# A third tile-output buffer, interleaved 2 KB stores, and a new written-out order in a two-layer MoE kernel

## The chip, the cores and the metric

The kernel runs on one core of one Trainium2 chip. The metric is the device time of one execution in microseconds (us). TensorE is called PE in the rows, VectorE DVE, ScalarE ACT, GpSimd POOL and SyncE SP; SP issues all plain DMAs of this kernel after its first instructions, POOL issues the indirect ones.

## What is computed

4096 tokens of 256 values pass two layers, each with a residual. Cut to what matters:

```python
# layer 1: adapter linear, then top-2 of 8 experts plus a shared expert
h = x @ W.T + lora(x, A[idx], Bm[idx], scalings[idx])
top_scores, sel = top_k(sigmoid(h @ gate_w.T), 2)
routed = sum over k of silu((h * s_k) @ w1[e].T) * ((h * s_k) @ w3[e].T) @ w2[e].T, with e = sel[:, k]
x = x + routed + silu(h @ ws1.T) * (h @ ws3.T) @ ws2.T
# layer 2: per-batch 32x32 mixing, Hadamard transform, int8 activations, ternary weights
y = einsum('bct,bcd->bdt', x, cw[cond])
u = square(relu(hbitlinear(y, w_up)))        # 256 -> 512
x = x + hbitlinear(u, w_down)                # 512 -> 256
# weight_quant: clip(round(w / mean(|w|)), -1, 1) * mean(|w|)
```

## The kernel before, in words

**Order.** Every piece of work is a small function that is registered with `at(engine, name, key, fn)`. The n-th use of a name gets the n-th number of its list in the table `TIME` (lines 56 to 335), and each engine runs its functions in the order of these numbers. So `TIME` is no timing of the chip, but a written-out order of the five instruction streams; an engine that waits in one function holds all that follow. In the text, a function and its count in that list are written as `xt` 0 or `load_tile` 13.

**Front part.** Eight blocks of 512 tokens. `load_xT` (773) brings a block in transposed, `load_x` (764) brings the residual into X1; `x_hi`/`x_lo`, `xa`, `xam`, `xa_hi`/`xa_lo` prepare it in pieces of fp32r high and low parts; `h0w` (841) and `h0` (851) make the hidden rows and the gate logits, `ht_out` (864) copies them to SBUF. `s_up`, `s_silu`, `s_times3`, `s_h_hi`/`s_h_lo`, `s_down`, `s_out` are the shared expert, twice a block. The start also folds gate and shared weights (`fold_*`, `shared_*`).

**Routing.** Five groups of blocks (1, 1, 2, 2, 2). A chain of small VectorE operations (`logits`, `nonzero`, `sigmoid`, `top1`, `top2`), a few matmuls (`rank`, 1043) and `place` (1065 to 1082) give each token a row in an expert-sorted buffer `hs` in DRAM; POOL then writes the rows with indirect DMAs (`scatter`, 1096; 64 in all, two for each tile of 128 tokens). Tables of which 128-row tiles belong to which expert are `first_*`, `count`, `jumps`, `last_tables`; `home` (1198 to 1208) says for each token where its two results will lie.

**Expert tiles.** 71 tiles of 128 rows in 36 pairs; 25 tiles (13 pairs, the last of one tile) come from the first four blocks, 46 (23 pairs) from the rest. For a pair: `load_tile` (1304) into one of four XIN buffers, `scol` (1328), `xt` (transpose, 1338), `xt_hi` (1351), `xt_lo` (1356), `up` (1371), `silu` (1385), `times3` (1392), `ht` (1403), `h_hi` (1410), `h_lo` (1415), `down` (1425), `y_out` (1434, PSUM to the buffer YS) and `y_put` (1441, YS to a DRAM tensor `ys`). YS has two buffers: `y_out` of pair r waits until the store of pair r-2 has landed. A pair is stored tile after tile, each partition in two runs of 1 KB. The first seven pairs of the second phase are stored twice, into both DRAM tensors.

**Collect and layer 2.** `collect` and `collect2` (1469, POOL, 64 indirect DMAs) add each token's two expert rows to X1. The first one of each half waits for `home` of that half and for the stores of all pairs that it may read (`puts_done`, 1446). Layer 2 is done in 16 blocks of 256 tokens (`mix` 1535, `had1`, `round1`, `turn1`, `wide`, `relu`, `square`, `had2`, `round2`, `turn2`, `narrow`, `finish`, `store`); `load_bd` (1522) brings the mixing matrices of two blocks into a buffer that `clear_bd` (1477, POOL) has cleared, for which it waits for the `x_lo` of the last block.

**Layer-2 weights.** `load_wq` (558) loads them over the front rows, `weight_sums` (718) reduces both, `weight_total` sums over partitions, and `ternary` (731 to 748) is one function with eleven VectorE operations: the scales, then three operations for each of the two weights. The first consumers are in block 0 of layer 2.

**SP's order around the change** is, by its numbers: `load_xT` 0 (block 1), `load_x` 0 to 3, `load_expert` 0 to 4, ..., `load_xT` 6, `load_bd` 0 and 1, `load_tile` 0 to 7, `y_put` 0, ..., `y_put` 6, `load_wq`, `load_tile` 13 and 14, `y_put` 7.

```python
            def load_tile(e):
                if i == 0:
                    for b in range(ENDS[p - 1] if p else 0, ENDS[p]):
                        scattered(e, b)
```

## Time and profile before

| | us |
|---|---|
| three runs: median (lowest to highest) | 415.29 (414.65 to 417.42) |
| the profiled execution, its own time | 416.46 |
| its span, first to last instruction | 414.5 |
| mean granted TensorE clock | 0.923 of full speed |
| PE matmul busy | 342.8 (83%) |
| DVE busy | 267.6 (65%) |
| ACT busy | 231.1 (56%) |
| POOL busy | 168.2 (41%) |

Times inside the kernel are counted from the first instruction. A busy PE is not one at its peak, since matmuls are pipelined and their ends are modelled. What an engine waited for is inferred from semaphore events; "issue" and "remote" are waits that the profile could put down to nothing.

### The profile page before, as it was taken

Reading aid. Unit: us, or ns where it says so; the run is one execution under the profiler, and the core shown is the slowest. Engines: PE = TensorE matmul, PEld = TensorE weight load, DVE = VectorE, ACT = ScalarE, POOL = GpSimd, SP = SyncE. Lnnn points to the kernel's source line nnn. Section 1 sums busy time; section 2 is a strip of 40 time slices with the busy share of each in tenths; the row PEclk is TensorE's granted clock in tenths of the full one; section 3 lists DMA queues with packets and bytes.
Section 4 is the critical chain, followed back from the end, with each engine's and each line's share of the span. In section 5 each row is a group of like instructions: output and inputs, shape, how many; then the busy total and the mean of one; then the engine's idle time right before and its main releaser. Section 6 shows DMA issues by size and latency. Waiting matters only on the chain.

```text
span 414.5 us, 8760 instructions
## 1 busy us (share of the span) xinstructions
PE 342.8 (83%) x2564; PEld 318.6 (77%) x2564; DVE 267.6 (65%) x750; ACT 231.1 (56%) x535; POOL 168.2 (41%) x147
## 2 busy tenths in 40 slices
PE   7899878853995377079979999799998999889995
PEld 7799767853994377079968999799987798779884
DVE  2589626923782055169566555389686898899784
ACT  4466213212322052156536787489796878898864
POOL 1100554373017605710000007788874888884000
PEclk9999969976798869589969999899999999999998
DMA  7994623221026325351654988976785755656013
GB/s 200 379 371 148 219 80 117 88 107 65 2 53 200 128 80 196 132 162 47 214 172 121 289 258 216 205 131 116 127 183 124 123 74 75 106 94 127 27 51 101
DMA packets 53947, 59.15 MB, mean 143 GB/s; under 512 B 9872, under 2 KB 47888, under 8 KB 53904
## 3 DMA queue, kind: packets, MB, share of 16 engines
q1 hardware_dynamic: 40896, 40.94, 31.5%
q0 software_dynamic: 12432, 17.57, 21.0%
q8 instruction: 23, 0.38, 0.4%
q14 instruction: 20, 0.16, 0.1%
q10 hardware_dynamic: 576, 0.10, 0.1%
HBM read 33.00 MB, written 25.59 MB: 141 GB/s over the span
## 4 chain that ended last, share of the span: by engine, by line
PE 47%; issue 19%; POOL 9%; DMA 6%; another core or an unknown queue 5%; ACT 5%; DVE 5%; SPq 3%; ACTq 1%; DVEq 0%; POOLq 0%
PE UP L1371 11%; PE DN L1425 5%; POOL X L1469 5%; POOL hs L1096 4%; PE TR L1338 4%; PE UP L900 3%; PE AUX L841 3%; DMA XR<-in_xT 2%; PE UP L905 2%; PE AUX L851 2%; DMA ys<-YS 2%; PE DN L937 2%; DMA XIN<-hs 2%; PE HT L1403 1%
## 5 line engine op out<-in xcount | busy, mean ns | idle before, releaser
L1469 POOL DMA_INDIRECT X<-ys,POSY x64 | 102.8, 1607 | 98.5 <-DMA ys<-YS 71.5
L1096 POOL DMA_INDIRECT hs<-ZF,POS x64 | 62.1, 970 | 81.2 <-DVE POS L1082 63.2
L1371 PE MATMUL UP<-WH,XSH 128*128 x142 | 46.0, 324 | 0.7 <-DVE T L1392 0.4
L1356 DVE TENSOR_TENSOR XSL<-TR,XSH 128x512 fp32r<-128x512 f32 (+1 forms) x36 | 24.5, 680 | 33.7 <-ACT XSH L1351 19.2
L1338 PE MATMUL TR<-CON,XIN 128*128 128x128 f32 x142 | 23.8, 294 | 22.8 <-issue 20.4
L1371 PE MATMUL UP<-WH,XSL 128*128 x142 | 42.6, 300 | 0.0
L1371 PE MATMUL UP<-WL,XSH 128*128 x142 | 42.6, 300 | 0.0
L1338 PEld LDWEIGHTS TR<-CON,XIN 128*128 128x128 f32 x142 | 17.4, 150 | 24.6 <-issue 24.1
L841 PE MATMUL AUX<-WH,ZR 128*128 128x264 f32 x128 | 27.9, 310 | 9.4 <-issue 5.6
L1392 DVE SCALAR_TENSOR_TENSOR T<-UP,SCOL,T 128x128 f32<-128x128 f32 x71 | 21.5, 345 | 21.6 <-ACT T L1385 19.5
L1385 ACT ACTIVATE T<-UP,SCOL 128x128 f32<-128x128 f32 x71 | 22.3, 369 | 21.0 <-PE UP L1371 12.7
L1371 PEld LDWEIGHTS UP<-WH,XSH 128*128 128x128 f32 x142 | 29.9, 211 | 1.5 <-issue 1.3
L1351 ACT ACTIVATE XSH<-TR 128x512 fp32r<-128x512 f32 (+1 forms) x36 | 21.1, 586 | 17.4 <-remote 13.9
L841 PEld LDWEIGHTS AUX<-WH,ZR 128*128 128x128 f32 x128 | 22.1, 208 | 11.2 <-issue 9.0
L1371 PEld LDWEIGHTS UP<-WH,XSL 128*128 128x128 f32 x142 | 29.8, 210 | 0.0
L1371 PEld LDWEIGHTS UP<-WL,XSH 128*128 128x128 f32 x142 | 29.6, 208 | 0.0
L864 ACT ACTIVATE ZF<-AUX 128x264 f32<-128x264 f32 x32 | 12.1, 388 | 29.9 <-PE AUX L851 16.2
L1434 ACT ACTIVATE YS<-DN 128x512 f32<-128x512 f32 (+1 forms) x36 | 21.4, 594 | 11.8 <-PE DN L1425 4.6
L1425 PE MATMUL DN<-WH,HH 128*128 x71 | 22.9, 323 | 3.3 <-ACT YS L1434 3.3
L900 PE MATMUL UP<-ZR,WH 128*128 128x256 f32 x128 | 25.4, 292 | 0.0
L851 PE MATMUL AUX<-WH,ZR 128*128 128x264 f32 x64 | 14.9, 323 | 9.6 <-remote 4.9
L900 PEld LDWEIGHTS UP<-ZR,WH 128*128 128x128 f32 x128 | 20.7, 198 | 0.1
(279 smaller groups left out, 1012.3 us busy)
## 6 DMA issues: line engine op xcount, KB each, us to landing
ys<-YS SPq DMA_DIRECT2D x42, 256.0 KB
XIN<-hs SPq DMA_DIRECT2D x71, 132.0 KB
X<-in_x SPq DMA_DIRECT2D x8, 512.0 KB, 9.1
out<-X SPq DMA_DIRECT2D x16, 256.0 KB, 2.1
X<-in_WE SPq DMA_DIRECT2D x8, 384.0 KB, 8.9
ZF<-in_xT SPq DMA_DIRECT2D x4, 512.0 KB, 5.1
XR<-in_xT SPq DMA_DIRECT2D x4, 512.0 KB
hs<-ZERO SPq DMA_DIRECT2D x8, 132.0 KB
```

The lines of the kernel that those rows point to most:

```text
L841: mm = e.matmul(AUX[t % 2][:, 0:PITCH], xx[:, k, tok], w[:, c], start=(n == 0), stop=False, skip_group_check=True)
L851: mm = e.matmul(AUX[t % 2][:, 0:PITCH], xx[:, tok], w[:, c], start=False, stop=(n == 2), skip_group_check=True)
L900: mm = e.matmul(UP[s % 2][:, i * 256:i * 256 + 256], w[:, c:c + P], xx[:, k, tk], start=(n == 0), stop=False)
L1096: e.indirect_dma_start(hs, bass.IndirectOffsetOnAxis(ap=POS[:, k, t0 + t:t0 + t + 1], axis=0), HT[:, slot + t, :], None).then_inc(s_st[b % ...
L1338: mm = e.transpose(TR[:, k * 256 + c * P:k * 256 + (c + 1) * P], XIN[:, r % NX, c, k * P:(k + 1) * P], IDENT)
L1356: e.tensor_tensor(XSL[:, r % 2, :, 0:n], trv, XSH[:, r % 2, :, 0:n].bitcast(F32), ALU.subtract)\
L1371: mm = e.matmul(UP[s % 2][:, c * 256:c * 256 + 256], v[:, r % 2, k, c * P:(c + 1) * P], w[:, cols], start=(n == 0), stop=(n == 5))
L1385: ins = e.activation(tv[:, c, :], upv[:, c, 0, :], ACT.Silu, scale=SCOL[:, r % 3, c:c + 1])
L1392: ins = e.scalar_tensor_tensor(out=tv[:, c, :], in0=upv[:, c, 1, :], scalar=SCOL[:, r % 3, c:c + 1], in1=tv[:, c, :], op0=ALU.mult, op1=AL ...
L1425: mm = e.matmul(DN[:, c * D:(c + 1) * D], hh[:, s % 3, c * P:(c + 1) * P], w[:, cols], start=(j == 0), stop=(j == 2))
L1434: e.activation(YS[:, r % 2, 0:tiles, :], DN[:, 0:tiles * D].rearrange("p (c d) -> p c d", c=tiles), ACT.Copy).then_inc(S["ye"], 1)
L1469: e.indirect_dma_start(X1[:, tt, :], None, ys[p], bass.IndirectOffsetOnAxis(ap=POSY[:, k, tt:tt + 1], axis=0), compute_op=ALU.add).then_in ...
```

## The change

There are four parts.

1. YS has three buffers (`NY = 3`) in place of two, with one more semaphore; `y_out` of pair r waits for the store of pair r-3. The set of buffers that layer 2 later takes from YS is cut to the first two.
2. A pair is stored as one run of 2 KB for each partition (rows 2q and 2q+1 of a 256-row slot), so the DRAM row of a result changes: `home` maps a row to its new place with seven more small operations in each half. A pair of a single tile is stored with both columns, so that one store is 256 KB in place of 128.
3. `ternary` is cut into single functions: the two sums, four for the scales, and six for the rounding, each with its own place in the order.
4. All of `TIME` is new. On SP, `load_bd` 0 and 1 come after `load_tile` 4 in place of ahead of `load_tile` 0; `load_x` 0 and 1 come ahead of `load_xT` 0, and the first experts ahead of `load_x` 2 and 3; `y_put` 7 comes ahead of `load_wq`, and `load_tile` 13 to 16 follow it. On PE, the order was `xa` 7, `s_down` 9, `h0w` 28, `rank` 3, `h0w` 29, `h0` 28, `s_down` 10, `h0w` 30, `h0` 29, `s_down` 11, `h0` 30, `h0w` 31, `xt` 0, `h0` 31, `xt` 1, `up` 0, `xt` 2, `up` 1; it becomes `rank` 3, `h0w` 28, `xa` 7, `h0w` 29, `s_down` 9, `xt` 0, `s_down` 10, `h0` 28 and 29, `xt` 1, `up` 0, `h0w` 30 and 31, `s_down` 11, `ht` 0, `h0` 30, `xt` 2, `h0` 31, `up` 1, `xt` 3, `up` 2. `down` 7 comes ahead of `xt` 12. On ACT, `fold_hi` comes ahead of `x_hi` 1 in place of behind it. On DVE, `fold_lo` comes ahead of `x_lo` 1, and `x_lo` 7 behind the last `top2` step of group 3; the second `home` ends behind `xt_lo` 12 in place of 11; the weight sums come behind `times3` of pairs 15 and 16 in place of ahead of `xt_lo` 13, and the rounding is spread over pairs 20 and on.

The diff, its tables and repeats cut:

```diff
 TIME = {
...
-    "weight_sums": [140.3194],
...
-    "ternary": [143.3874],
...
+    "weight_sums": [155.1700, 157.9480],
...
+    "ternary": [168.3530, 171.4650, 174.8710, 177.6490, 180.7620, 183.1340],
...
-    "load_bd": [85.8898, 87.8098, 197.3063, 220.6661, 241.3842, 245.4578, 266.5993, 274.0965],
...
+    "load_bd": [92.2905, 94.2105, 195.1750, 217.5290, 236.4120, 242.3840, 251.2130, 274.1380],
...
 NX = 4
+NY = 3
...
         ys = [nc.dram_tensor(f"ys{i}", (n * P, D), F32, kind="Internal").ap()
-              for i, n in enumerate((TILES[0] + 2 * CARRIED[0], TILES[1]))]
+              for i, n in enumerate((2 * PAIRS[0] + 2 * CARRIED[0], 2 * PAIRS[1]))]
...
-        YS = sb("YS", [P, 2, 2, D])
+        YS = sb("YS", [P, NY, 2, D])
...
-        s_y = [sem(f"p_y{i}") for i in range(2)]
+        s_y = [sem(f"p_y{i}") for i in range(NY)]
...
+        def weight_mean(e):
             e.wait_ge(S["wtot"], 1)
             e.tensor_scalar(SW[:, 2:4], AUX[0][:, 0:2], 1.0 / (D * HID), EPS, ALU.mult, ALU.max).then_inc(S["sw"], 1)
...
-            n = 0
-            for raw, q, c in ((WUR, WU, 4), (WDR, WD, 5)):
-                e.tensor_scalar(raw, raw, SW[:, c:c + 1], MAGIC, ALU.mult, ALU.add).then_inc(S["wt"], 1)
-                e.wait_ge(S["wt"], n + 1)
-                e.tensor_scalar(raw, raw, MAGIC, 1.0, ALU.subtract, ALU.min).then_inc(S["wt"], 1)
-                e.wait_ge(S["wt"], n + 2)
-                e.tensor_scalar(q[:, :, :], raw, -1.0, None, ALU.max).then_inc(S["wt"], 1)
-                n += 3
-        at("vector", "ternary", 0, ternary)
...
+        def ternary_scale(e, raw, c):
+            e.wait_ge(S["sw"], 2)
+            e.tensor_scalar(raw, raw, SW[:, c:c + 1], MAGIC, ALU.mult, ALU.add).then_inc(S["wt"], 1)
+
+        def ternary_round(e, raw, n):
+            e.wait_ge(S["wt"], n)
+            e.tensor_scalar(raw, raw, MAGIC, 1.0, ALU.subtract, ALU.min).then_inc(S["wt"], 1)
+
+        def ternary_clip(e, raw, q, n):
+            e.wait_ge(S["wt"], n)
+            e.tensor_scalar(q[:, :, :], raw, -1.0, None, ALU.max).then_inc(S["wt"], 1)
...
-                e.tensor_tensor(POSY[:, :, lo:hi], POSF[:, :, lo:hi], SUMS[:, :, 0:n], ALU.add).then_inc(S["hom"], 1)
+                sums, part = SUMS[:, :, 0:n], OVER[:, 0:2 * n].rearrange("p (k t) -> p k t", k=2)
+                e = yield e.tensor_tensor(sums, POSF[:, :, lo:hi], sums, ALU.add)
+                e = yield e.tensor_scalar(part, sums, 0.5 - P, 0.5 / P, ALU.add, ALU.mult)
+                e = yield e.tensor_scalar(part, part, MAGIC, None, ALU.add)
+                e = yield e.tensor_scalar(part, part, MAGIC, -2.0 * P, ALU.subtract, ALU.mult)
+                e = yield e.tensor_tensor(part, part, sums, ALU.add)
+                e = yield e.tensor_tensor(sums, sums, part, ALU.add)
+                e = yield e.tensor_scalar(part, part, float(P), 1.0 - 2 * P, ALU.is_ge, ALU.mult)
+                e.tensor_tensor(POSY[:, :, lo:hi], sums, part, ALU.add).then_inc(S["hom"], 1)
...
-            put = 16 * sum(len(homes(q)) for q in range(r % 2, r - 1, 2))
+            put = 16 * sum(len(homes(q)) for q in range(r % NY, r - NY + 1, NY))
...
-                if r >= 2:
-                    e.wait_ge(s_y[r % 2], put)
-                e.activation(YS[:, r % 2, 0:tiles, :], DN[:, 0:tiles * D].rearrange("p (c d) -> p c d", c=tiles),
+                if r >= NY:
+                    e.wait_ge(s_y[r % NY], put)
+                e.activation(YS[:, r % NY, 0:tiles, :], DN[:, 0:tiles * D].rearrange("p (c d) -> p c d", c=tiles),
...
-                    e.dma_start(ys[k][slot * P:slot * P + n, :].rearrange("(c q) d -> q c d", q=P), YS[:, r % 2, 0:tiles, :])\
-                     .then_inc(s_y[r % 2], 16)
+                    rows = ys[k][slot * P:(slot + 2) * P, :].rearrange("(q c) d -> q c d", q=P)
+                    e.dma_start(rows, YS[:, r % NY, :, :])\
+                     .then_inc(s_y[r % NY], 16)
```

## Rows read from the trace of the kernel before

**Rows 1.** Windows: stretch, length, busy us (instructions) of PE, PEld, DVE, ACT, POOL; PEclk, DMA, GB/s

```profile
127.00:150.00 23.00, 10.21 (x51) 9.09 (x49) 6.33 (x23) 5.41 (x19) 12.28 (x13) 0.75 0.39 131
150.00:177.00 27.00, 13.91 (x120) 13.58 (x119) 10.46 (x40) 6.46 (x20) 14.39 (x15) 0.75 0.46 154
200.00:219.00 19.00, 15.30 (x100) 14.21 (x98) 11.18 (x24) 8.28 (x25) 0.00 (x0) 0.82 0.62 198
219.00:263.00 44.00, 43.02 (x358) 41.91 (x358) 25.99 (x64) 33.51 (x103) 10.88 (x7) 1.00 0.83 232
```

**Rows 2.** Timelines of POOL, SP's queue and DVE, 86 to 126: start us, us, what

```profile
97.64 0.96 POOL L1096 DMA_INDIRECT hs<-ZF,POS  x1 [0.30 <-issue]
115.68 0.95 POOL L1477 MEMSET ZF<- 128x1024 f32 x1 [17.08 <-DVE ZR L790]
123.00 0.96 POOL L1096 DMA_INDIRECT hs<-ZF,POS  x1 [6.36 <-DVE POS L1082]
...
116.72 3.67 SPq L1522 DMA_DIRECT2D ZF<-gd  x8
121.56 4.16 SPq L1304 DMA_DIRECT2D XIN<-hs  x8
...
87.50 0.24 DVE L1153 TENSOR_SCALAR ROW<-ROWF,BASE 128x32 int32<-128x32 f32 x1
```

**Rows 3.** Timeline of PE, first pairs and the later gap

```profile
126.96 0.60 PE L1338 MATMUL TR<-CON,XIN 128*128 128x128 f32 x4
131.56 0.78 PE L1338 MATMUL TR<-CON,XIN 128*128 128x128 f32 x4 [3.62 <-issue]
138.63 1.02 PE L1338 MATMUL TR<-CON,XIN 128*128 128x128 f32 x4 [3.73 <-issue]
147.01 0.69 PE L1403 MATMUL HT<-CON,T 128*128 128x128 f32 x2 [4.80 <-DVE T L1392]
...
176.66 1.09 PE L1338 MATMUL TR<-CON,XIN 128*128 128x128 f32 x4 [13.09 <-issue]
```

**Rows 4.** Timeline of ACT over the same stretch, first and last of three waits

```profile
130.09 0.60 ACT L1351 ACTIVATE XSH<-TR 128x512 fp32r<-128x512 f32 x1 [2.52 <-remote]
...
145.69 0.63 ACT L1385 ACTIVATE T<-UP,SCOL 128x128 f32<-128x128 f32 x2 [7.79 <-remote]
```

**Rows 5.** Timelines of PE, SP's queue and DVE where the second phase starts

```profile
211.55 0.57 PE L1425 MATMUL DN<-WH,HH 128*128 x1 [1.58 <-ACT YS L1434]
...
202.98 1.95 SPq L1304 DMA_DIRECT2D XIN<-hs  x4
...
215.61 0.69 DVE L748 TENSOR_SCALAR WD<-ZF 128x1024 bf16<-128x1024 f32 x1
```

**Rows 6.** Timelines of SP's queue, PE, ACT and POOL where the last pairs are stored

```profile
306.30 3.26 SPq L1441 DMA_DIRECT2D ys<-YS  x2
...
313.00 0.28 PE L1425 MATMUL DN<-WL,HH 128*128 x1
...
313.71 0.60 ACT L1434 ACTIVATE YS<-DN 128x512 f32<-128x512 f32 x1 [1.17 <-DMA ys<-YS]
...
317.25 1.55 POOL L1469 DMA_INDIRECT X<-ys,POSY  x1 [5.57 <-issue]
```

**Rows 7.** Waits of ACT for landed stores: us in total, times, longest

```profile
ACT YS L1434 <- DMA ys<-YS: 2.4, 2, 1.2
```

**Rows 8.** DMA queue in 396:399 (one store, 1 KB runs), then 27:30 (loads, longer rows)

```profile
q1 hardware_dynamic: 272, 0.26, 25.8%
...
q1 hardware_dynamic: 407, 1.18, 100.2%
```

**Rows 9.** The last, small operation of home on DVE: ns min/median/max

```profile
L1208 DVE TENSOR_TENSOR POSY<-POSF,SUMS x2: 182/185/188, 117.3 to 196.1; 128x32 int32<-128x32 f32 x2
```

**Rows 10.** Timelines of ACT and PE at the start

```profile
12.46 1.06 ACT L785 ACTIVATE ZR<-XR 128x1024 fp32r<-128x1024 f32 x1 [2.56 <-DMA XR<-in_xT]
...
15.79 0.48 PE L841 MATMUL AUX<-WH,ZR 128*128 128x264 f32 x2 [1.46 <-DVE WL L693]
```

More of the change, by code:

```diff
@@ L86 @@
-    "make_identity": [25.9753],
-    "weight_sums": [140.3194],
-    "weight_total": [142.7168],
-    "ternary": [143.3874],
-    "clear_bd": [84.7415],
-    "load_x": [2.4001, 2.8801, 3.3601, 3.8401, 33.9057, 34.3857, 34.8657, 35.3457],
-    "x_hi": [5.4267, 8.6171, 23.0947, 34.5461, 52.5760, 56.8132, 70.2973, 81.0623],
-    "x_lo": [6.4950, 10.0788, 24.1630, 35.8700, 53.6443, 57.9759, 71.6030, 83.4751],
-    "xa": [7.7587, 13.9407, 30.3751, 39.4219, 57.0619, 61.5261, 75.1159, 85.9205],
-    "xam": [9.4785, 15.5905, 32.3084, 41.7024, 60.3236, 63.3032, 76.7657, 87.5703],
@@ new lines @@
+    "load_x": [1.9201, 2.4001, 5.7601, 6.2401, 26.3175, 33.7645, 34.2445, 34.7245],
+    "x_hi": [4.4968, 11.1835, 23.0050, 33.0434, 52.5760, 56.8132, 69.5081, 83.5136],
+    "x_lo": [5.8855, 11.6508, 23.4937, 36.0498, 53.7517, 57.8482, 71.1045, 85.2977],
+    "xa": [7.0710, 18.2373, 28.9033, 38.2559, 57.0619, 60.8199, 72.9973, 87.5265],
+    "xam": [8.3598, 20.0936, 30.6802, 40.0129, 59.0152, 62.4965, 74.6555, 89.2991],
+    "xa_hi": [7.8830, 19.2681, 31.9967, 40.2266, 57.9998, 60.2322, 73.4813, 87.9087],
@@ L334 @@
+    "weight_floor": [163.9470],
+    "weight_floor2": [166.5080],
 }
@@ L1440, in y_put @@
                 for k, slot in homes(r):
-                    e.dma_start(ys[k][slot * P:slot * P + n, :].rearrange("(c q) d -> q c d", q=P), YS[:, r % 2, 0:tiles, :])\
-                     .then_inc(s_y[r % 2], 16)
+                    rows = ys[k][slot * P:(slot + 2) * P, :].rearrange("(q c) d -> q c d", q=P)
+                    e.dma_start(rows, YS[:, r % NY, :, :])\
+                     .then_inc(s_y[r % NY], 16)
             at("sync", "y_put", r + 2, y_put)
         def puts_done(e, pairs):
-            for j in range(2):
-                e.wait_ge(s_y[j], 16 * sum(len(homes(q)) for q in range(j, pairs, 2)))
+            for j in range(NY):
+                e.wait_ge(s_y[j], 16 * sum(len(homes(q)) for q in range(j, pairs, NY)))
         def plan_collect(p):
```

176 lines of the change are left out of this document (94 added, 82 removed), and 256 rows, old and new, of the table TIME.

## The prediction

> **What bounds the kernel now.** I read the page first (PE busy 83% of the span, its clock full over the last third), then the table of windows, then the chain of waits and the timelines of single engines where the windows show a hole.
>
> The windows say where time can be won [rows 1]. From 219 us on PE is filled: 43.02 busy of 44. A pair of expert tiles costs it about 2.8 us and nothing else holds it, and in layer 2 it stays near that. The holes are earlier: in 127 to 150 PE works 10.21 of 23 us and in 150 to 177 13.91 of 27, at a granted clock of 0.75, so between the two levels; in 200 to 219 15.30 of 19 at 0.82. Together 29.6 us stand there, of some 50 in the whole of the run behind the start.
>
> Two things make the first hole. One is SP's order. The last row scatter of the first four blocks goes out at 97.64, and the table of tile rows has been ready since 87.50 [rows 2], so the first tile load could go at about 101. But two `load_bd` stand ahead of it, and they wait for POOL's memset at 115.68, which itself waits for the last block's `x_lo`; their eight DMAs take 116.72 to 120.39, and the tiles go at 121.56 [rows 2]. The other is that, while POOL issues a burst of 16 scatters (123.00 is the first of one), each hand-over from PE to ACT comes late: 2.52 us before the first `xt_hi`, 7.79 before the first `silu`, with one of 5.7 between them, all put down to nothing that the profile knows [rows 4]. PE then stands 3.62, 3.73 and 4.80 us, and 13.09 in the next burst [rows 3]. I don't know the mechanism; I take the late hand-overs as given for as long as a burst runs.
>
> **The change, part by part.** The sum is made against the profiled execution, 416.46 us with a span of 414.5, so 1.96 us lie around the span and stay. That execution is 1.17 us above the median 415.29; the saving is taken from the median.
>
> *SP's order and PE's order at the first pairs.* Tile load 0 is freed of both `load_bd`: it can go at about 101, 20 us earlier. PE asks for it later than that. In the new order `xt` 0 is ahead of `h0` 28 to 30, `s_down` 10 and 11 and `h0w` 30 and 31: seven steps, some 4.0 us of matmuls, and the stop of 1.3 that stood among them. So `xt` 0 moves from 126.96 to about 121.3, and the work it jumps over is done behind it, in the time in which PE stood. The most that this can save is the 5.7 us of that shift, about half of the 12.15 us of the three stops [rows 3]. The least is a loss: the last block's `h0` 31, and with it the last group's routing and the last burst, come later, and more hand-overs may fall into the burst; the mean of the three is (2.52 + 5.7 + 7.79)/3 = 5.3 us each, so one more than before and nothing saved is -5. I take a saving of 3.0: at least one hand-over moves ahead of 123, but the blocks' own hand-overs take a place in the burst. The moved `load_bd` now wait behind tile load 4 and hold tile load 5, which needs `xt` 1 anyway; their first reader is layer 2, over 100 us later.
>
> *The start of the second phase.* Tile load 13 goes at 202.98 and PE passes over into it with a stop of 1.58 (and 1.32 ahead of it), 3.70 idle in all and a low clock [rows 1, 5]. SP now sends `y_put` 7 ahead of the weights, but `down` 7 has moved ahead of `xt` 12, so this store should be ready some 3 to 4 us earlier than it was, and the load about 1 to 2 us earlier. The eleven operations of `ternary`, of which the last and typical one takes 0.69 up to 216.30 and all some 5.0, stood in one piece ahead of DVE's work for the second pair of the new phase [rows 5]; spread over pairs 20 and on they lie where DVE is busy 25.99 of 44 us and PE is full [rows 1], so they cost nothing there. If that cover were gone they would cost 5.0 once. For all of this I take 2.0, with 0 (tile 15 must now land before `y_out` 9, so ACT may stop again) and 4.5 (all idle time and some clock) as ends.
>
> *The third buffer.* ACT waited for a landed store twice, 2.4 us together [rows 7]. The last one counts: `y_out` 35 starts at 313.71, while its matmuls were over at about 313.3 [rows 6]; so the wait costs the path 0.4, and POOL's second half of the collects, which starts at 317.25 once that store has landed [rows 6], comes 0.4 earlier, after which PE is late next. Of the other wait, in the full stretch, PE feels perhaps 0.3 to 0.5. I take 0.8, from 0 to 2.4.
>
> In the Trainium skill the page "DMA: Bandwidth & Descriptors" (Anatomy of one DMA) fits a DMA as 2.0 us plus its bytes over 436 GB/s, which makes an estimate of 2.6 us for 256 KB. The rows have the store of pair 33 issued by 309.56 and its release of `y_out` 35 at 313.71, some 4.1 us [rows 6]. By the fit, an estimate, it would have landed ahead of the matmuls and the third buffer would be worth nothing there: the sum would be 411.3.
>
> *2 KB runs.* 272 packets of nearly 1 KB take 25.8% of 3 x 16 us, 12.4, so 46 ns each or 48 ns for 1 KB; 407 packets of 2.9 KB take 48.1 us, 118 ns each or 41 ns for 1 KB [rows 8]. So a 256 KB store takes the 16 engines 0.78 us now and 0.66 to 0.78 then. 42 stores save at most 5 us of DMA time, where the share is 0.83 [rows 1] and PE does not wait for it: 0, at most 0.5 in the last store. The single-tile pair's 128 KB more are 0.4 us of DMA once, in the quiet time around 210.
>
> *home.* Seven small operations more in each half. The row nearest is the last one, 185 ns on 128x32 [rows 9]; the first half has 1.3 us more in the dense piece around 110 to 118 where the routing chain runs too. They interleave with it, so between 0 and 1.3 us on the third burst's start; in the second half DVE has idle time. I take a loss of 0.5. If the chain did not interleave it would be 2.6 for both.
>
> *The start.* `load_x` 0 and 1, 1 MB, go ahead of block 1's transposed tokens, for which ACT waited until 12.46 [rows 10]. At 1.18 MB in 3 us [rows 8] that is 2.7 us more. Against it `fold_hi` and `fold_lo` no longer stand behind that block, which frees PE's first `h0w` (15.79, after 1.46 for WL [rows 10]) about 1.2 us earlier, and the experts land earlier. PE does other work first, so I take a loss of 0.5, from -1 (a gain) to +2.7.
>
> Layer 2 and the full stretch are reordered too, with PE full: 0, give or take 1.5.
>
> Sum: -3.0 -2.0 -0.8 +0.5 +0.5 = -4.8. 415.29 - 4.8 = 410.5.
>
> **Rivals.** *The burst eats it.* The pairs start at 121.3, but the last burst and its hand-overs end when they did and PE idles the same 25.9 us in 127 to 177 [rows 1]. For it: PE stopped for 13.09 in a burst although tiles lay ready. Against it: less remains to be done behind the burst. Then -1.8 is left, 413.5.
>
> *More is won.* The whole 5.7 us in front, the whole 4.5 at the phase change, and +0.2 for the rest: 415.29 - 5.7 - 4.5 + 0.2 = 405.3. For it: three stops give 12.15 us of room [rows 3] and the phase change 3.70.
>
> *Hand-overs pile up in the burst, slower.* Place: 123 to 146. PE's new order has in that stretch `ht` 0, `xt` 2, `up` 1, `xt` 3 between the pieces of the last block, each behind an answer from ACT and DVE. Before, three hand-overs fell there. Price: 5.3 us for each more. It decides from the second one: two more are +10.6, minus the 4.8 that the rest and one saved piece give, about +5.8: 421. One more alone ends with no change (415.29 - 1.8 + 5.3 - 3.0 = 415.8). Against it: several answers can come in one wait, since ACT works off what has piled up.
>
> *It does nothing at the place it is aimed at.* If the tile load had been late for the scatters' landing and not for `load_bd`, nothing moves in front: 413.5 as in the first rival, and part of its chance.
>
> **How the numbers follow.** Forecast 410.5, chance 0.45, its own range 407 to 413. The burst eats it, 413.5: 0.25. More is won, 405.3: 0.13. One hand-over more, 415.8: 0.09. Two, 421: 0.08. A measurement of this kernel tells about 1% from no change, so faster means under 411.1: two thirds of the forecast's 0.45, all of 0.13, and a few hundredths of the first rival, 0.47. Slower, over 419.4: 0.09. The rest, 0.44, is the same. The range for 8 in 10 is 404.5 to 417.5: below it lie some 0.07, above it 0.10.
>
> **What would show it.** Right: the first tile loads issued near 101 us, ahead of the `load_bd` DMAs; `xt` 0 at 119 to 122; PE busy in 127 to 150 above 13 us; no DVE operation of over 2 us in one piece at the phase change, and the second phase's first load by 201; no wait of `y_out` for a store; POOL's second half starting 4 to 6 us before 317.25. Wrong: if the stretch of 127 to 177 again holds over 24 us of idle PE; if ACT's second `x_hi` starts after 15 us and PE's first stops after 20 us grow by over 2; or if PE's busy time per pair in the full stretch leaves 2.8 us, since then the bound is another.

## The result and the profile after

| | before | after |
|---|---|---|
| median of 10 runs each, same chip (lowest to highest), us | 416.07 (414.29 to 417.42) | 426.77 (424.80 to 429.25) |
| ratio, 95% interval | | 1.0268 [1.0234, 1.0302] |
| profiled execution: own time / span, us | 416.46 / 414.5 | 427.77 / 425.3 |
| mean granted TensorE clock | 0.923 | 0.912 |

The change makes the kernel 10.7 us slower, where 410.5 was forecast. Of the two traces the spans differ by 10.8 us; outside the span lie 2.5 us in after, where the forecast let 1.96 stay. The medians below take in slow runs, while a ratio and its interval leave out those over 1.5% above the fastest of the same kernel, so the two can differ a little. The windows of after in the stretches of [rows 1], and one more, 177 to 200:

```profile
127.00:150.00 23.00, 6.79 (x52) 6.04 (x50) 4.16 (x8) 3.40 (x13) 14.25 (x15) 0.75 0.39 125
150.00:177.00 27.00, 19.43 (x164) 18.82 (x162) 14.74 (x59) 10.88 (x32) 10.39 (x11) 0.94 0.43 143
177.00:200.00 23.00, 12.46 (x85) 12.46 (x86) 10.34 (x31) 8.27 (x27) 4.97 (x6) 0.65 0.31 98
200.00:219.00 19.00, 16.31 (x135) 15.67 (x134) 12.09 (x42) 10.68 (x35) 0.00 (x0) 1.00 0.57 185
219.00:263.00 44.00, 42.30 (x357) 41.50 (x356) 29.97 (x72) 31.83 (x99) 7.48 (x5) 1.00 0.75 227
```

PE works 6.79 us in the first stretch where it worked 10.21, and idles 23.8 us in 127 to 177 where it idled 25.9 [rows 1]; but now the hole goes on behind 177, with 10.5 of 23 us idle. The last two stretches are about as full as before.

The stops themselves, from PE's timeline (start, length, what, and in brackets the idle time ahead and who ended it):

```profile
58.45 0.78 PE L875 MATMUL AUX<-WH,ZR 128*128 128x264 f32 x2 [4.12 <-issue]
62.66 0.78 PE L875 MATMUL AUX<-WH,ZR 128*128 128x264 f32 x2 [3.21 <-remote]
...
126.72 0.60 PE L1370 MATMUL TR<-CON,XIN 128*128 128x128 f32 x4
149.62 0.69 PE L1435 MATMUL HT<-CON,T 128*128 128x128 f32 x2 [14.49 <-DVE T L1424]
187.54 0.69 PE L1435 MATMUL HT<-CON,T 128*128 128x128 f32 x2 [16.01 <-DVE T L1424]
...
379.35 2.04 PE L1568 MATMUL AUX<-ZF,X 128*128 128x128 f32 x8 [4.25 <-DMA X<-ys,POSY]
```

and ACT's, which stands between PE and these stops:

```profile
66.04 0.39 ACT L888 ACTIVATE ZF<-AUX 128x264 f32<-128x264 f32 x1 [13.02 <-issue]
...
148.30 0.62 ACT L1417 ACTIVATE T<-UP,SCOL 128x128 f32<-128x128 f32 x2 [11.93 <-remote]
186.22 0.62 ACT L1417 ACTIVATE T<-UP,SCOL 128x128 f32<-128x128 f32 x2 [15.25 <-remote]
```

PE's `up` 0 was over at 131.3. ACT read its result (`silu`, 148.30) 17 us later, and PE, with `ht` 0 next in its new order, stood for 14.49 of them. Before, the waits of ACT in this burst were 2.52 to 7.79 [rows 4] and the stops of PE 3.62 to 4.80 [rows 3]. POOL's timeline, with the first scatter, one in the middle of what is now one run of sixteen, the burst in question and two gathers of the second half:

```profile
48.31 1.01 POOL L1120 DMA_INDIRECT hs<-ZF,POS  x1 [28.28 <-DVE ZF L1057]
58.50 0.96 POOL L1120 DMA_INDIRECT hs<-ZF,POS  x1 [0.30 <-issue]
...
125.56 0.97 POOL L1120 DMA_INDIRECT hs<-ZF,POS  x1 [1.78 <-DVE POS L1106]
...
321.60 1.55 POOL L1502 DMA_INDIRECT X<-ys,POSY  x1 [6.50 <-DMA ys<-YS]
375.07 1.96 POOL L1502 DMA_INDIRECT X<-ys,POSY  x1 [0.31 <-DMA X<-ys,POSY]
```

The bursts run from 48.31, 82.87, 125.56 and 163.56 here; before from 44.23, 57.49, 78.58, 123.00 [rows 2] and 158.18. The first two groups' scatters have grown together. POOL's second half of the collects starts at 321.60, not 4 to 6 us ahead of 317.25 [rows 6] but 4.4 behind it.

Where the 10.8 us came up, read off the timelines of POOL (starts) and the ends of the spans, for this pair and for the experiments told below:

```
                     group 3's  last     last     first    last    end of  end less
                     burst      burst    scatter  gather   gather  span    last gather
before               78.58      158.18   177.14   249.63   377.68  414.5   36.8
after                82.87      163.56   182.54   254.11   383.30  425.3   42.0
parts_old_order      77.42      157.70   177.00   250.55   378.79  415.5   36.7
old_front            77.77      157.62   176.53   251.72   378.40  419.3   40.9
new_front            81.98      162.00   180.96   256.32   383.77  420.7   36.9
new_to_start         78.72      160.13   179.20   251.49   377.57  414.0   36.4
new_to_60            81.93      163.14   182.21   255.53   383.53  420.5   37.0
new_to_90            81.15      161.77   180.77   252.87   382.57  420.5   37.9
mid_new              77.71      160.56   179.58   255.87   383.40  420.0   36.6
old_to_237           77.53      158.72   177.69   250.25   375.79  416.6   40.8
old_new_collects     77.88      159.28   178.41   252.62   377.92  419.5   41.6
new_to_60_pause      78.41      159.20   178.36   251.57   378.86  415.8   36.9
after_pause          77.35      150.18   173.12   235.95   363.61  405.7   42.1
after_pause_collects 77.82      148.81   171.78   235.77   362.81  399.7   36.9
old_pause8           78.58      152.47   175.65   241.97   366.39  403.4   37.0
old_pause4           77.22      137.09   161.96   217.76   345.35  381.9   36.6
old_pause2           77.48      133.86   156.98   215.30   342.67  379.5   36.8
```

So two losses: 5.4 us have gone by the last scatter and are carried to the last gather (5.6), and 5.2 more lie behind the last gather, where nothing was expected. 4.3 of the first are there when group 3's burst starts, ahead of the stretch on which the forecast rested.

### The profile page after: what moved, and what is told of

It reads as the page before. It is cut to its first block, busy times and chain, and to the rows that moved or that the text cites. A ratio compares the mean times of both kernels' runs of the same rounds, so it can differ in the third digit from the quotient of the medians.

```text
span 425.3 us, 8775 instructions
## 1 busy us (share of the span) xinstructions
PE 339.0 (80%) x2564; PEld 316.3 (74%) x2564; DVE 269.5 (63%) x764; ACT 229.8 (54%) x535; POOL 171.0 (40%) x147
## 4 chain that ended last, share of the span: by engine, by line
PE 39%; issue 16%; another core or an unknown queue 10%; DMA 9%; DVE 9%; ACT 7%; POOL 5%; SPq 2%; ACTq 1%; DVEq 0%; POOLq 0%
PE UP L1403 6%; POOL X L1502 5%; DMA X<-ys,POSY 5%; PE AUX L865 4%; PE DN L1457 4%; PE UP L924 4%; DMA XR<-in_xT 3%; PE AUX L875 2%; PE TR L824 2%; PE TR L1370 2%; PE DN L961 2%; PE UP L929 2%; ACT YS L1466 1%; PE HT L1435 1%
## 5 line engine op out<-in xcount | busy, mean ns | idle before, releaser
L1502 POOL DMA_INDIRECT X<-ys,POSY x64 | 104.6, 1635 | 96.7 <-DMA ys<-YS 77.1
L1403 PE MATMUL UP<-WH,XSH 128*128 x142 | 43.1, 303 | 0.4 <-DVE XSL L1388 0.4
L1403 PE MATMUL UP<-WH,XSL 128*128 x142 | 40.6, 286 | 0.0
L1403 PE MATMUL UP<-WL,XSH 128*128 x142 | 40.4, 285 | 0.0
L1435 PE MATMUL HT<-CON,T 128*128 128x128 f32 x71 | 14.8, 291 | 30.8 <-DVE T L1424 30.5
L1435 PEld LDWEIGHTS HT<-CON,T 128*128 128x128 f32 x71 | 9.0, 148 | 31.6 <-DVE T L1424 31.1
L1403 PEld LDWEIGHTS UP<-WH,XSH 128*128 128x128 f32 x142 | 27.7, 195 | 0.8 <-issue 0.6
L1403 PEld LDWEIGHTS UP<-WH,XSL 128*128 128x128 f32 x142 | 27.5, 194 | 0.0
L1403 PEld LDWEIGHTS UP<-WL,XSH 128*128 128x128 f32 x142 | 27.4, 193 | 0.0
L1370 PE MATMUL TR<-CON,XIN 128*128 128x128 f32 x142 | 22.8, 285 | 3.3 <-DVE XSL L1388 1.7
## 6 DMA issues: line engine op xcount, KB each, us to landing
X<-in_WE SPq DMA_DIRECT2D x8, 384.0 KB, 10.7
```

What stands on the lines that cost most here:

```text
L1370: mm = e.transpose(TR[:, k * 256 + c * P:k * 256 + (c + 1) * P], XIN[:, r % NX, c, k * P:(k + 1) * P], IDENT)
L1403: mm = e.matmul(UP[s % 2][:, c * 256:c * 256 + 256], v[:, r % 2, k, c * P:(c + 1) * P], w[:, cols], start=(n == 0), stop=(n == 5))
L1435: mm = e.transpose(hb[:, c * P:(c + 1) * P], T[:, s % 3, c * P:(c + 1) * P], IDENT)
L1502: e.indirect_dma_start(X1[:, tt, :], None, ys[p], bass.IndirectOffsetOnAxis(ap=POSY[:, k, tt:tt + 1], axis=0), compute_op=ALU.add).then_in ...
```

## The experiments

The orders are put together from the two tables of `TIME` by a rule; the kernel files hold the numbers that it gives. Each result names the median, the median of the kernel before beside it on the same chip, and the ratio with its interval. Each row of the table above is one execution.

**The edits or the order.** `parts_old_order` has the three edits to the code and the old order, `order_alone` the reverse, but for the rounding's single operations; it has the short `home` too.

```diff
 # parts_old_order: all of the new code
-TIME = NEW
+TIME = OLD        # home's seven operations and the rounding's ten in one piece each
 # order_alone: all of the new order
-NY = 3
+NY = 2
-rows = ys[k][slot * P:(slot + 2) * P, :].rearrange("(q c) d -> q c d", q=P)
+rows = ys[k][slot * P:slot * P + n, :].rearrange("(c q) d -> q c d", q=P)
```

> All three edits to the code (third YS buffer, interleaved 2 KB stores with the seven more operations of home, the weight rounding as single operations) but every instruction in the order of before; the rounding's operations stand together where the one block stood. Theory 'order': the 10.7 us come from the new order alone, the edits are worth -1 to +1, so 415 to 417 us. Rival 'edits': interleaved rows make stores or collects land later, or the third buffer moves transfers into each other; then most of the 10.7 stays, 424 to 427.

> The new order with two YS buffers, tile-after-tile stores of 1 KB runs and the short home; only the weight rounding stays in single operations, as the order needs them apart. Theory 'order': 426 to 429 us, at or a little above after, since y_out may wait for a store now and then. Rival 'edits': 416 to 419.

Measured: `parts_old_order` 417.13 beside 417.13, 0.9998 [0.9967, 1.0028]; `order_alone` 426.15 beside 417.13, 1.0206 [1.0152, 1.0260]. The edits cost and bring nothing that shows; the order costs 9.0 us, nearly all of what the change costs. The rival is out.

**Front or rest.** The cut is at 145 of the program's own numbers, between the pairs of the first and the second phase.

```diff
 # old_front
-t = NEW[name][i]
+t = OLD[name][i] if OLD[name][i] < 145 else NEW[name][i] + 1000
 # new_front
+t = NEW[name][i] if NEW[name][i] < 145 else OLD[name][i] + 1000
```

> Order of before for the start, the shared expert and the pairs of the first phase, the new order from the second phase on; code as after. First collect stood 4.35 us later in after, the end 10.8 later. Theory 'two places': the front lost 4.4 us and the rest 6.3 by its own order: 422 to 423 us, first collect again near 250. Rival 'all follows from the front' (the lateness at the first collect makes the waits for collects behind it): 415 to 417. Rival 'the front is harmless' (its lateness is covered): 426.

> The complement: new order up to the second phase, the order of before from there on; code as after. Theory 'two places': 420 to 421 us, first collect near 254. Rival 'all follows from the front': 426 to 427. Rival 'the front is harmless': 416.

Measured: `old_front` 422.53 beside 417.13, 1.0135 [1.0074, 1.0195]; `new_front` 427.31 beside 417.13, 1.0270 [1.0200, 1.0339], its four runs from 423.68 to 430.27. Both parts lose, so "two places" stands for `old_front`; for `new_front` it forecast 420 to 421 and missed. The profiled execution of `new_front` is its fastest run, with a span of 420.7. In the table the part behind the last gather goes with the rest's order alone (40.9 and 36.9), the last scatter with the front's (176.53 and 180.96). The two excesses, 5.4 and 10.2, add to more than 10.7: the parts are not independent, and a seam between two orders is itself a third one.

**Where in the front.**

```diff
 # new_to_start, new_to_60, new_to_90: T = 24, 60, 90
-t = NEW[name][i]
+t = NEW[name][i] if NEW[name][i] < T else OLD[name][i] + 1000
 # mid_new
+t = OLD[name][i] if OLD[name][i] < 90 else NEW[name][i] + 1000 if NEW[name][i] < 145 else OLD[name][i] + 2000
```

> New order only for what the program's own clock puts before 24 (loads, first products, first half of the shared expert), the rest in the order of before; code as after. In after the gather stood at 18.16 and the first scatter at 48.31 (15.69 and 44.23 before). Theory 'start': the start itself makes the routing late and all behind carries it: first scatter 46.5 or later, 3 us or more above before, 419.5 to 421. Rival 'burst': the start costs 1 us or less, since the pairs of the shared expert done early are work that does not come again, 416 to 418; the loss is made between the first scatter and the phase change.

> New order before 60 on the program's clock (that is up to about 66 us of the profile, with the first two groups' scatters), then the order of before. In after the 16 scatters of the first two groups ran as one burst from 48.31 (before: 44.23 and 57.49, with a gap of 3.4), and PE stopped 4.12 + 3.21 in it (before 2.88 + 2.02). Theory 'start': no more than new_to_start, 419.5 to 421. Rival 'burst': group 3's scatters start near 82 (77.4 with the old order), 420 to 422, against 416 to 418 for new_to_start.

> New order before 90 on the program's clock (all blocks' first work but the last one's, up to the first pair), then the order of before. If the whole loss of the front is made ahead of the first pair (my reading: the last burst's start 158.18 to 163.56 was carried over from 78.58 to 82.87 plus about 1): near new_to_60 + 0 to 1, 420 to 423, last burst near 162. Rival 'hand-overs of the pairs pile up in the third and fourth bursts' (PE stops of 14.49 before 149.62 and 16.01 before 187.54 in after): no more than 417 to 419, and the step to new_front (427.3, runs from 423.7) is made by the pairs' order.

> Order of before up to 90 and from 145 on (the program's clock), the new order between: last block's first work, the first 13 pairs with clear_bd, load_bd and the tile loads. It holds the term that the prediction put at -3.0 (bounds -5.7 to +5). By the prediction: 413 to 414. Theory now, 'the pairs' hand-overs pile up in the third and fourth bursts whatever is issued earlier': 2 to 6 above before, 418 to 423, with one wait of PE for T above 10 us in each of the two bursts. Rival 'only in company with a late front': 416 to 417.

Measured, beside 415.98 for the first three and 415.46 for the last: `new_to_start` 417.15, 1.0037 [0.9997, 1.0078]; `new_to_60` 420.86, 1.0100 [1.0061, 1.0139]; `new_to_90` 421.16, 1.0103 [1.0058, 1.0149]; `mid_new` 423.10, 1.0210 [1.0130, 1.0289]. The start costs 1.2 or nothing, the stretch from 24 to 60 a further 3.7, that to 90 no more; of `new_to_start` and `new_to_60` the rival "burst" holds. And the new order around the first pairs, alone between old ones, costs 7.6, the upper end of what the pile-up theory said.

`mid_new` does not hold all of the forecast's term, though. `load_bd` 0 and 1 have the numbers 85.8898 and 87.8098 in the old order, so with the cut at 90 they stay ahead of the tile loads, which go at 120.48, about as in before (121.56 [rows 2]). It is PE's order that costs 7.6, without SP's. SP's part is in `new_to_90`, where six tiles are loaded from 103.91, ahead of `load_bd` at 121.41, with PE's first pairs in the old order: that is level with `new_to_60`, so tile loads that go 17 us earlier brought nothing that shows. PE's stops in `mid_new` are those of after:

```profile
144.80 0.69 PE L1603 MATMUL HT<-CON,T 128*128 128x128 f32 x2 [13.73 <-issue]
184.53 0.69 PE L1603 MATMUL HT<-CON,T 128*128 128x128 f32 x2 [16.00 <-DVE T L1592]
```

The profiled executions of `mid_new` and `parts_old_order` differ by less than the medians, 4.5 us in span: 2.6 show at the last scatter (179.58 against 177.00), 5.3 at the first gather (255.87 against 250.55). Part of the 7.6 may be the seam behind it.

**Behind the last gather.** `old_to_237` is new only from 237 on. `old_new_collects` has the old order and only the 32 gathers of the second half in the new sequence; `after_old_collects` is after with these 32 in the old one.

```diff
 # POOL, end of the second half (a: collect, b: collect2 of a token tile)
-23b 24b 25a 26a 27a 25b 28a 29a 26b 27b 28b 30a 29b 31a 30b 31b
+25a 23b 24b 25b 26a 27a 28a 29a 30a 31a 26b 27b 28b 29b 30b 31b
```

> Order of before up to 237 on the program's clock (through the experts' pairs and the first half's collects), the new order only for the second half's collects and the second layer on them; code as after. old_front took 422.5, 5.4 over before, and its trace shows the last collect where before has it (378.4 against 377.7) but 40.9 us behind it instead of 36.8. Theory 'tail': the order of the second layer's last blocks makes those 4 to 5 us by itself: 421 to 423. Rival 'wait for the collects': the new tail is only worse when the pairs ahead of it are in the new order too: 416 to 418.

> Order of before everywhere, but the 32 accumulating gathers of the second half stand in the sequence that after has (the slots of before, so nothing else moves); code as after. In the new sequence the last gather that the mix of the 14th pair of tiles (tiles 26 and 27) needs stands 60th of 64 instead of 58th, as six first gathers (26 to 31) go out ahead of it. Theory 'gather sequence': from this mix to the end it is 44.8 us in before and 45.1, 44.8, 45.95 in the three runs with the new tail, so the end follows it: two places of 1.86 us later, 3 to 5 us above before, 419.5 to 421.5, with PE waiting for X<-ys at this mix. Rival 'tensor order of the tail' (PE's own new sequence loses the time): 416 to 418.

> The complement: after, with the 32 gathers of the second half in the sequence of before (in after's slots). Theory 'gather sequence': after less 3 to 5, 422 to 424, PE's wait of 4.25 at 379.35 gone or below 1. Rival 'tensor order of the tail': 426 to 428.

Measured: `old_to_237` 423.27 beside 415.98, 1.0188 [1.0110, 1.0266], four runs from 419.34; `old_new_collects` 419.07 beside 415.49, 1.0094 [1.0064, 1.0124]; `after_old_collects` 420.14 beside 415.49, 1.0080 [1.0041, 1.0119]. So the sequence alone costs 3.6 us, and taken out of after it gives back 6.0 of the 10.7 by the medians (excess 4.65 in place of 10.70) and 7.8 by the two ratios, more than the 3 to 5 expected; the mix that stopped for 4.25 us now stops for 1.24, for ACT. POOL issues in order at 1.86 us a gather. `mix` 11 needs the gather `23b`, which stood 49th of 64 and stands 50th now; `mix` 13 needs `27b`, 58th and now 60th. In after PE stops for both landings, 2.24 us at 358.69 and 4.25 at 379.35. In `old_new_collects` it stops at the first alone. POOL's timeline with `23b`, then PE's with `mix` 11 and eight matmuls soon behind it, for `parts_old_order`, which has the same code and the old sequence, then for `old_new_collects`:

```profile
348.98 1.70 POOL L1669 DMA_INDIRECT X<-ys,POSY  x1 [0.30 <-issue]
...
352.94 1.13 PE L1735 MATMUL UP<-ZF,X 128*128 128x128 f32 x8 [0.75 <-issue]
...
356.13 1.19 PE L1789 MATMUL UP<-HAD,WH 128*128 128x256 f32 x8
```

```profile
351.29 1.55 POOL L1669 DMA_INDIRECT X<-ys,POSY  x1 [0.30 <-issue]
...
355.14 1.34 PE L1735 MATMUL UP<-ZF,X 128*128 128x128 f32 x8 [2.62 <-issue]
...
359.26 2.06 PE L1789 MATMUL UP<-HAD,WH 128*128 128x256 f32 x8
```

The mix starts 4.0 and 3.9 us behind the start of its gather, and is 2.2 us later here, with a stop of 2.62 in place of 0.75. Behind the longer stop the same eight matmuls take 2.06 us in place of 1.19: the granted clock of 356 to 363 is 0.52 here, the lower of its two levels, and 1.00 there. At `mix` 12 the lag is 3.8 (366.54 against 362.74), at the end of the span 4.0. So one place in the sequence costs its 1.86 us and, at a lower clock, nearly as much again. `old_to_237`, with PE's new tail as well, has twice the excess of the sequence alone (7.3, but from four runs); that PE's order of the tail costs something of its own is not excluded by it.

Mixes in before stand close behind their gathers too. POOL's timeline with `25b` and `27b` and PE's with `mix` 12 and 13:

```profile
357.84 1.55 POOL L1469 DMA_INDIRECT X<-ys,POSY  x1 [0.30 <-issue]
...
365.41 1.55 POOL L1469 DMA_INDIRECT X<-ys,POSY  x1 [0.31 <-issue]
...
361.83 1.13 PE L1535 MATMUL AUX<-ZF,X 128*128 128x128 f32 x8 [0.80 <-DMA X<-ys,POSY]
...
369.70 1.13 PE L1535 MATMUL AUX<-ZF,X 128*128 128x128 f32 x8
```

`mix` 12 stops 0.80 us for its landing, 4.0 us behind the gather's start. `mix` 13 comes 4.3 us behind its own (365.41 to 369.70) with PE busy right up to it, so it did not wait, but had little to spare: some 0.3 us, an estimate from the 2.4 us that `mix` 12 waited from the end of its gather's instruction (359.39 to 361.83). From that mix to the end of the span it is 44.8 in before, 44.8 in `old_new_collects` and 45.9 in after. The wait that I expected by name at `mix` 13 of `old_new_collects` isn't there: PE is busy up to it.

In the Trainium skill, the page "DMA: Bandwidth & Descriptors" (Anatomy of one DMA) has 2.0 us plus the bytes over 436 GB/s, which makes an estimate of 2.3 for the 128 KB of one gather. From the end of POOL's instruction to the mix that stopped for it the rows have 2.4 in before (359.39 to 361.83) and 2.3 in after (377.03 to 379.35): counted so, the trace agrees; from the start of the instruction it is 4.0 and 4.3.

**What a pause does.** These kernels add work that is no part of what is computed: POOL writes an unused tile, in a chain, between scatters.

```diff
+IDLE = sb("IDLE", [P, PITCH])
...
 def scatter(e, t, k):
+    if g >= 2 and t == 4 and k == 0:       # old_pause8; new_to_60_pause: g == 1 and t == 0
+        for _ in range(11):                # old_pause8_long: 15
+            e.wait_ge(s_idle, idled[0])
+            e.memset(IDLE[:, :], 0.0).then_inc(s_idle, 1)
+            idled[0] += 1
 # old_pause4: t in (2, 4, 6), 5 writes; old_pause2: t > 0, 2 writes
 # after_pause: t == 4 of g >= 2 and t == 0 of g == 1, 11 writes, in the new order
```

> new_to_60 (420.9) with eleven chained writes of a tile of its own on POOL, some 3.5 to 5 us, between the scatters of the first group and those of the second: it puts back the gap that before has at 54 to 57.5, and makes the second group's scatters later by as much. Theory 'length of the burst': PE's results reach ACT 6 us late only in an unbroken burst (h0 ended at 59.4, was read at 66.04 in after); with the gap ACT's wait of 11.69 falls under 8, group 3's scatters start before 80.5 (81.93 without), 418 to 420. Rival 'lateness by order': the delay is the same and the pause is only added or hidden, group 3 at 81.9 or later, 421 or more.

> Code of after in the order of before (417.1), with the same pause on POOL after the eighth of the sixteen scatters in each of the last three bursts. Theory 'length of the burst': ACT's waits of 8.76, 2.52 and 7.79 in the bursts and PE's of 4.62, 3.73 and 4.80 fall to 3 or less, which gives back more than the 4 us that each burst's last scatter is late: 410 to 416. Rival 'number of scatters in flight is not what delays' (each burst only ends 4 us later, and tile loads with it): 420 to 428.

Measured beside 415.49: `new_to_60_pause` 417.25, 1.0002 [0.9956, 1.0047]; `old_pause8` 406.31, 0.9762 [0.9691, 0.9833]. ACT in `new_to_60`, then POOL and ACT in `new_to_60_pause`:

```profile
62.59 0.39 ACT L1061 ACTIVATE ZF<-AUX 128x264 f32<-128x264 f32 x1 [11.69 <-issue]
```

```profile
56.12 4.10 POOL L1299 MEMSET IDLE<- 128x264 f32 x11
60.38 0.97 POOL L1301 DMA_INDIRECT hs<-ZF,POS  x1 [0.16 <-issue]
...
78.41 0.96 POOL L1301 DMA_INDIRECT hs<-ZF,POS  x1 [6.64 <-DVE POS L1281]
...
57.66 0.39 ACT L1063 ACTIVATE ZF<-AUX 128x264 f32<-128x264 f32 x1 [6.80 <-PE AUX L1050]
```

POOL does 4.10 us of needless work, the second group's scatters go later, and group 3's start 3.5 us earlier (78.41 for 81.93), since ACT waits 6.80 us for PE's result and not 11.69. The excess falls from 4.9 to 1.8, which is most of the 3.7 of the stretch from 24 to 60. In the old order the same pause in the last three bursts wins 9.2 us, more than forecast, though ACT still waits up to 8.67 us and PE 5.36 in the bursts, where 3 or less was expected: lateness in the bursts was a cost of the kernel before too.

> after with a pause on POOL (eleven chained writes, 4.1 us in the runs before) between the first two groups' scatters and after the eighth scatter of each later burst. Theory 'length of the burst': it takes back the 3.7 of the second stretch and, in the other bursts, 9 to 11 as in old_pause8: 412 to 416, no wait of PE for T over 8 us where after has 14.49 and 16.01. Rival 'lateness of its own order': only the first pause helps and the others are paid: 421 to 427.

> The same and the gathers of the second half in the sequence of before. If the two causes are all of it: 4 to 6 below after_pause and within 3 of old_pause8, 405 to 411. If a third part of the order loses too: 411 to 416, above old_pause8 by 5 or more.

Measured beside 415.46: `after_pause` 409.01, 0.9843 [0.9760, 0.9927], PE's longest stop in a burst now 5.59; `after_pause_collects` 405.20, 0.9767 [0.9716, 0.9817]. From after's excess of 10.7 the pauses take 17.1, more than forecast, and the gathers 3.8 more, just under what was expected. The gathers' part is in the table too: 42.1 us behind the last gather with the new sequence, 36.9 with the old one. What is left lies level with `old_pause8` (1.8 to 2.8% below before, by the intervals, against 1.7 to 3.1%): with both causes gone the new order, PE's tail in it, has no further loss that shows, within some 3 us.

> Code of after, order of before, pauses of five writes (1.9 us) after every fourth scatter of the last three bursts instead of 4.1 after the eighth; each burst ends 1.5 later than in old_pause8. Theory 'length of the unbroken run': waits of PE and ACT in the bursts at 3 or less (old_pause8 still had 5.36 and 8.67), 402 to 406. Rival 'sum of the pause, or one gap late in the burst is what lets the queue drain': 406 to 411.

> As old_pause8, but with fifteen writes in the one pause (about 5.6 us, the sum that the three pauses of old_pause4 have in each burst). Theory 'length of the unbroken run': what counts is that no run exceeds four scatters, so this stays near old_pause8 (406.3) or above: 404 to 409. Rival 'sum of the pause': it comes down to old_pause4 (387.9): 386 to 392.

> Pauses of two writes (about 0.75 us) after every second scatter of the last three bursts, 5.2 us in sum. Theory 'length of the unbroken run': waits no longer than in old_pause4, 384 to 389. Rival 'the gap must be long enough for what is queued to drain' (0.75 us is too short for it): between old_pause8 and old_pause4 or above, 390 to 410.

Measured: `old_pause4` 387.88 beside 415.46, 0.9359 [0.9308, 0.9410]; `old_pause8_long` 411.08 beside 416.78, 0.9858 [0.9770, 0.9947]; `old_pause2` 380.48 beside 416.78, 0.9095 [0.9016, 0.9175]. The same 5.6 us in one piece bring nothing over 4.1, in three pieces 27.6 us, and 5 us in seven pieces 36.3. The shorter runs gave far more than forecast (402 to 406, and 384 to 389), the longer pause a little less (404 to 409); in `old_pause4` PE's longest stop in the bursts is still 4.37, where 3 or less was expected. So it is the length of the unbroken run of scatters, not the sum of the pauses, and 0.71 us between two pairs of scatters is enough. Shorter runs also mean more gaps; these kernels don't tell the two apart. POOL in `old_pause2`, and its windows:

```profile
88.52 0.96 POOL L1295 DMA_INDIRECT hs<-ZF,POS  x1 [0.30 <-issue]
89.48 0.71 POOL L1293 MEMSET IDLE<- 128x264 f32 x2
90.34 0.96 POOL L1295 DMA_INDIRECT hs<-ZF,POS  x1 [0.16 <-issue]
```

```profile
127.00:150.00 23.00, 18.97 (x154) 17.98 (x152) 14.95 (x55) 10.87 (x33) 16.49 (x26) 0.93 0.69 226
150.00:177.00 27.00, 22.34 (x174) 20.72 (x175) 19.11 (x57) 13.48 (x45) 6.58 (x10) 0.97 0.51 165
200.00:219.00 19.00, 19.00 (x164) 18.87 (x163) 10.69 (x26) 15.51 (x47) 3.16 (x2) 1.00 0.81 252
```

PE is busy 41.31 of the 50 us in which it was busy 24.12 [rows 1], at a granted clock of 0.93 and 0.97 for 0.75. Between 84 and 100 us, where before has two stops of over 4 us, its timeline has none that is listed. PE's longest stop in the bursts, 4.90 us at 113.28, is another matter, and so very likely are the 4.37 of `old_pause4` at the same place. ACT waits for the first tile load:

```profile
112.42 0.44 ACT L1535 ACTIVATE SCOL<-XIN 128x1 f32 x2 [6.59 <-DMA XIN<-hs]
```

In `old_pause2` it goes at 108.96, behind the `load_bd` DMAs of 104.10, since this is the old order. So the place at which the forecast aimed holds PE only once the bursts are broken; the new order of SP with such pauses was not tried. This version beats both kernels, by 9% and, over the two ratios to before, by 11%.

## Why the prediction was wrong

*What bounds the kernel.* The holes were named rightly, and so was their cause, late hand-overs in bursts. But I took these "as given for as long as a burst runs" and priced one at 5.3 us, a mean over three. The losses of the front follow from that error; the one behind the last gather has a cause of its own. PE's and ACT's timelines in after, first `xt` 1 and the first and the last matmul of `up` 0, then who read what:

```profile
129.27 0.60 PE L1370 MATMUL TR<-CON,XIN 128*128 128x128 f32 x4
...
129.62 0.36 PE L1403 MATMUL UP<-WH,XSH 128*128 x1
...
131.00 0.28 PE L1403 MATMUL UP<-WL,XSH 128*128 x1
```

```profile
132.73 0.39 ACT L888 ACTIVATE ZF<-AUX 128x264 f32<-128x264 f32 x1 [2.48 <-remote]
135.59 0.60 ACT L1383 ACTIVATE XSH<-TR 128x512 fp32r<-128x512 f32 x1 [2.47 <-issue]
```

The results of `h0` 29, `xt` 1 and `up` 0 were there within 1.9 us (129.4, 129.9, 131.3), and ACT read them at 132.73, 135.59 and 148.30. Between the first two PE issued 4 matmuls, between the last two 12: 0.7 and 1.06 us for each, where PE itself takes 0.12. The next burst has 16 matmuls in the 16.2 us up to 186.22, and before has 4 in 5.6 (131.56 to 137.16), 12 in 8.5 (to 145.69), 6 in 4.2 and 4 in 4.2 (to 170.99 and 175.20). So in a burst PE's results come through at 0.7 to 1.4 us for each matmul, 0.9 over all 58, and wait for the end of the run if many stand ahead. This is a reading of the rows of both kernels; that a pause lets the results through is shown, that their number is what counts was not tried by itself.

*SP's order and PE's order at the first pairs, -3.0, bounds -5.7 to +5.* The failed step. The tile loads were freed as said: eight DMAs at 106.21, 2.6 us behind the last scatter of the first four blocks (102.64 and 0.96 long), ahead of `load_bd`; and the next rows are the weights and the first tiles of the second phase.

```profile
106.21 4.01 SPq L1336 DMA_DIRECT2D XIN<-hs  x8
...
208.90 0.93 SPq L568 DMA_DIRECT2D ZF<-in_wdT  x2
210.83 5.42 SPq L1336 DMA_DIRECT2D XIN<-hs  x8
```

But freed loads alone brought nothing that shows (`new_to_90`). `xt` 0 stood at 126.72, not 119 to 122, as the front had come late; with the old front (`mid_new`) it starts at 123.34 after 2.32 us for its tile, so near the 121.3 of the forecast but for that wait. What failed is the saving behind it: the new order has the twelve matmuls of `up` 0 follow others at once inside the burst, with `ht` 0, which needs their answer by way of ACT and DVE, ahead of `h0` 30, `xt` 2 and all that follows. PE's order of this stretch measured +7.6 (`mid_new`, with its seam, without SP's part), beyond the upper bound of +5. That bound was one hand-over more. The rival with two, "hand-overs pile up in the burst", had the place, 123 to 146, and the mechanism, and its price for the stretch, +10.6 - 3.0 = +7.6, is what was measured. The size is luck: it was to be two more hand-overs of 5.3, and it was one long one in each of two bursts, with stops of PE of 13.73 and 16.00. It got 0.08. Its 421 for the whole lacks the other two losses.

Two of the forecast's signs of being wrong failed to show it by a hair: PE idles 23.8 us in 127 to 177, where over 24 was asked for, and ACT's second `x_hi` starts at 14.93, where 15 was. The hole had moved on past 177.

*A term that is missing.* The stretch from 24 to 60 had no term at all; it costs 3.7. I looked at the last three bursts because PE's stops were long there. Before has a gap of 3.38 us between the first two groups' scatters, and in after the first group is 4 us late, which closes the gap; the timelines of before that bear on it, where ACT waits in the first burst and is served in the gap:

```profile
55.63 0.39 ACT L864 ACTIVATE ZF<-AUX 128x264 f32<-128x264 f32 x1 [6.76 <-remote]
56.73 0.39 ACT L864 ACTIVATE ZF<-AUX 128x264 f32<-128x264 f32 x1 [0.71 <-PE AUX L851]
...
57.49 0.96 POOL L1096 DMA_INDIRECT hs<-ZF,POS  x1 [3.38 <-DVE POS L1082]
```

*Layer 2 and the full stretch, 0 give or take 1.5.* "PE full" was the reason, and it was wrong: the last mixes wait for POOL's gathers, which come 1.86 us apart, and a stop of PE can cost its clock as well. The sequence of the gathers measured +3.6 alone and 6.0 within after. The row that would have shown it is in before: `mix` 12, which stops 0.80 us for its gather although PE is busy 74.55 of the 80 us around it.

*The start of the second phase, -2.0.* The first load of the new phase goes at 210.83, not by 201, behind `load_wq` and two stores. In `old_front`, which has only this part and what follows in the new order, it is 75.2 us from the last scatter to the first gather, with the old order 73.6 (`parts_old_order`): +1.6. In after itself it is 71.6 and in before 72.5: -0.9. So the -2.0 is not seen, and the sign is open. That no operation of the rounding stands in one piece was right; no time won by it shows.

*Third buffer, 2 KB runs, home.* Together -0.3; measured 0.0, between -1.4 and +1.2 (`parts_old_order`, which keeps the rounding in one piece). ACT's two waits for a landed store are gone, as forecast. Whether the third buffer is worth the 0.8 or nothing, no run here tells: either is under what can be measured. The Trainium skill's page "DMA: Bandwidth & Descriptors" (Anatomy of one DMA) has its fit for DMAs that GpSimd issues, while this store is SP's.

*The start, +0.5, from -1 to +2.7.* +1.2, between -0.1 and +3.2 by the interval, so not told from nothing. The second `x_hi` moved from 12.46 [rows 10] to 14.93, 2.5 later, as the 2.7 us of loads ahead of it said.

*What stays open.* The parts' excesses do not add up, so how much of the 5.4 us at the last scatter belongs to the merged burst and how much to `ht` 0 in after itself is only bounded: 3.7 and 7.6 alone, 4.65 together when the gathers are put back. That the long answer of `up` 0 is what makes PE's new order slow is read from the rows; no kernel with `up` 0 or `ht` 0 alone moved was run. And by what PE's results are held back in a run of scatters no run here shows.

## What to carry to other kernels

A wait that the profile puts to nothing is to be tested before it is priced: here pauses of 0.7 us after every second indirect scatter were worth 9%, more than any order. Before one order is put in place of another, look at what stands behind an answer that comes in such a burst, and at how much was issued ahead of it. And where one queue issues a long series at a fixed pace, the places of its last members set the end even if no stop names them: compare the landing of each with the start of its consumer. When an experiment is cut out of two orders at a number, list which instructions fall on either side: `mid_new` left out half of the term that it was made for.

## What the runs showed of the hardware

While POOL issues indirect scatters of SBUF rows to DRAM back to back (0.96 us each, one every 1.27 us), results of PE reach ACT late, in after by up to 17 us, that one 2.8 us behind the end of the last scatter (144.55 and 0.96 long). Gathers that accumulate into SBUF, one every 1.86 us, show nothing of the kind: beside them PE is busy 74.55 of the 80 us from 320 to 400 in before. The instructions themselves are no slower: the copy of 128x264 takes ACT 0.39 us in a burst and outside it. In the Trainium skill the page "SBUF — State Buffer" (SBUF: two separate sides) has that engine ports and the ports of the DMAs don't contend, "A DMA cannot be slowed by a compute op, and vice versa". For the length of an instruction the trace agrees. What is late is the start of the reader; whether the result or the word that it is there comes late, these traces, in which the ends of matmuls are modelled, don't tell.

PE's granted clock fell after a stop in layer 2: 0.52 in the 7 us that follow soon behind 2.62 us without work (`old_new_collects`, 356 to 363), 1.00 in the same window behind 0.75 (`parts_old_order`).
